# LSTM, attention and GRU on eight cores: sweep state buffers, placement of base products and VectorE orders

## The diff under test

GRU sweep 9 writes its states to `g_h_at_base`, so the scan of sweep 10 no longer waits for `base_ready`, and ScalarE makes the copy `h_base` two steps later. TensorE does the experts' base products one step earlier each. The GRU's sums of changes are taken in sweeps 11 and 12 instead of 12 and 13, ahead of the scan of their step; the LSTM's keep their sweeps and go ahead of the input product. The three zero products a step are left out in LSTM sweep 11. On VectorE the last `add_x` of the attention stage goes behind the GRU's first candidate share, and the two reductions of `l_d` go one to the attention stage and one to GRU step 36. GpSimd sets one more column to zero at the start.

```diff
+        g_h_at_base = sb("g_h_at_base", [128, T + 1])
...
+        def exact_states(k, rough):
+
+            return g_h_at_base if rough and k == BASE_SWEEP else g_h
...
-        ALL_AT = {(-4, 0): 1, (-4, 2): 2, (-3, 1): 3, (-3, 3): 4}
-        ALL_COUNT = [1, 3, 3, 4]
+        L_ALL_AT, L_ALL_COUNT = [(-4, 0), (-4, 2), (-3, 1), (-3, 3)], [1, 3, 2, 4]
+        G_ALL_AT, G_ALL_COUNT = [(-5, 1), (-5, 3), (-4, 0), (-4, 2)], [3, 1, 4, 2]
...
-            for x in l_d + g_d + g_rough + [l_h, g_h, l_all_d, g_all_d]:
+            for x in l_d + g_d + g_rough + [l_h, g_h, g_h_at_base, l_all_d, g_all_d]:
...
-                act.activation(h_base[:, :], g_h[:, bass.ds(at + 1, CH)], ACT.Copy).then_inc(base_ready, 1)
+                act.activation(h_base[:, :], g_h_at_base[:, bass.ds(at + 1, CH)], ACT.Copy).then_inc(base_ready, 1)
...
-            BASE_AT = (BASE_SWEEP + 1) * NCH + 1
+            BASE_AT = (BASE_SWEEP + 1) * NCH + 3
...
+                        if rough and (before - LSTM_SWEEPS, i) in L_ALL_AT:
+
+                            dve.wait_ge(l_guess_ready, nth(s - LAG, k0, max(1, rough)))
+                            dve.tensor_tensor(l_all_d[:, i * CH + 1:(i + 1) * CH + 1], l_guess(i),
+                                              l_rough[(rough - 1) % 3][:, i * CH + 2:(i + 1) * CH + 2],
+                                              ALU.subtract).then_inc(l_all_d_ready, 1)
                     if s < n:
...
-                            if rough and (before - LSTM_SWEEPS, i) in ALL_AT:
-
-                                dve.tensor_tensor(l_all_d[:, i * CH + 1:(i + 1) * CH + 1], l_guess(i),
-                                                  l_rough[(rough - 1) % 3][:, i * CH + 2:(i + 1) * CH + 2],
-                                                  ALU.subtract).then_inc(l_all_d_ready, 1)
                             dve.tensor_tensor(change, state, l_guess(i), ALU.subtract).then_inc(l_d_ready, 1)
...
-                add_x(3)
+                return lambda: add_x(3)
...
-                        keep, new, h = g_keep, g_share(j), g_h
+                        keep, new, h = g_keep, g_share(j), exact_states(k, rough)
...
-                    if rough and s == (BASE_SWEEP + 1) * NCH:
-                        dve.wait_ge(base_ready, 1)
...
-                        if rough and (k - 1 - GRU_SWEEPS, j) in ALL_AT:
-
-                            dve.tensor_tensor(g_all_d[:, at], g_guess(j), g_rough[(rough - 1) % 3][:, at],
-                                              ALU.subtract).then_inc(g_all_d_ready, 1)
...
+                def sum_of_changes(s):
+
+                    k, j = k0 + s // NCH, s % NCH
+                    at = slice(j * CH + 1, (j + 1) * CH + 1)
+                    dve.wait_ge(g_guess_ready, nth(s, k0, max(1, rough)))
+                    dve.tensor_tensor(g_all_d[:, at], g_guess(j), g_rough[(rough - 1) % 3][:, at],
+                                      ALU.subtract).then_inc(g_all_d_ready, 1)
 
                 for s in range(n + 2):
                     if s < n and 0 < k0 + s // NCH < rough:
                         reset_state(s)
+                    if rough and ((s - 2) // NCH - 1 - GRU_SWEEPS, (s - 2) % NCH) in G_ALL_AT:
+                        sum_of_changes(s - 2)
                     if 0 <= s - 2 < n:
                         new_state(s - 2)
...
-            attention(([gu_first], [gu_negative, gu_remainder, own_offset], [x_plus_bias]))
+            last_x = attention(([lstm_changes(0), gu_first], [gu_negative, gu_remainder, own_offset], [x_plus_bias]))
...
-                beside={2 * NCH + 1: gu_second, 3 * NCH + 1: gu_third, (GRU_ROUGH + 1) * NCH: lstm_changes(0),
-                        (GRU_ROUGH + 2) * NCH: lstm_changes(1)})
+                beside={1: last_x, 2 * NCH + 1: gu_second, 3 * NCH + 1: gu_third, (GRU_ROUGH + 1) * NCH: lstm_changes(1)})
...
-                            pe.wait_ge(l_all_d_ready, ALL_COUNT[j])
+                            pe.wait_ge(l_all_d_ready, L_ALL_COUNT[j])
...
-                        for _ in range(FILL if rough and k < LSTM_SWEEPS - 1 else 0):
+                        for _ in range(FILL if rough and k < LSTM_SWEEPS - 2 else 0):
...
-                u = s - ((BASE_SWEEP + 2) * NCH + 1) + IN_LOOP[0]
+                u = s - (BASE_SWEEP + 2) * NCH + IN_LOOP[0]
...
-                            pe.wait_ge(g_all_d_ready, ALL_COUNT[j])
+                            pe.wait_ge(g_all_d_ready, G_ALL_COUNT[j])
```

More of the change, by code:

```diff
@@ L505, in gru @@
                     if k >= max(1, rough):
-                        states = g_rough[(k - 1) % 3] if rough and k == rough else g_h
+                        states = g_rough[(k - 1) % 3] if rough and k == rough else exact_states(k - 1, rough)
                         pool.wait_ge(g_r_ready, nth(s, k0, 1))
@@ L973, in state_change @@
                     at = slice(j * CH + 1, (j + 1) * CH + 1)
+                    h = exact_states(k, rough)
                     dve.wait_ge(g_h_ready, s + 1)
@@ L976, in state_change @@
                         dve.wait_ge(g_guess_ready, nth(s, k0, max(1, rough)))
-                        if rough and (k - 1 - GRU_SWEEPS, j) in ALL_AT:
-                            dve.tensor_tensor(g_all_d[:, at], g_guess(j), g_rough[(rough - 1) % 3][:, at],
-                                              ALU.subtract).then_inc(g_all_d_ready, 1)
-                        dve.tensor_tensor(g_d[k % 2][:, at], g_h[:, at], g_guess(j), ALU.subtract).then_inc(g_d_ready, 1)
-                    else:
-                        dve.tensor_copy(g_d[k % 2][:, at], g_h[:, at]).then_inc(g_d_ready, 1)
+                        dve.tensor_tensor(g_d[k % 2][:, at], h[:, at], g_guess(j), ALU.subtract).then_inc(g_d_ready, 1)
+                    else:
+                        dve.tensor_copy(g_d[k % 2][:, at], h[:, at]).then_inc(g_d_ready, 1)
+                def sum_of_changes(s):
[4 more added lines that the diff above has]
+                                      ALU.subtract).then_inc(g_all_d_ready, 1)
                 for s in range(n + 2):
@@ L1118, in stages @@
                 barrier(dve, 0)
-                attention()
+                attention()()
                 barrier(dve, 1)
```

## The program it belongs to

```python
# LSTM over 512 tokens, hidden size 128, first state = cond, first cell = 0
z = x_t @ Wx + b + h @ Wh
i, f, o, g = sigmoid(ai), sigmoid(af), sigmoid(ao), tanh(ag)
c = f * c + i * g
h = o * tanh(c)
# banded attention without softmax, span 32, then layer norm
q, k, v = split(h_all @ W_qkv + b_qkv)
out = ((q @ k.T) / sqrt(128 * 32) * band_mask) @ v
x = x + layer_norm(out) * ln_w + ln_b
# GRU over 512 tokens, with the condition as a constant input
z = sigmoid(x_t @ W_z + h @ U_z + vz)
r = sigmoid(x_t @ W_r + h @ U_r + vr)
hh = tanh(x_t @ W + (r * h) @ U + vh)
h = (1 - z) * h + z * hh
# 8 experts (128 -> 256 -> 128, relu), the two best by softmax gate
x = x + sum_e gate_topk[e] * (relu(h_all @ W1[e] + b1[e]) @ W2[e] + b2[e])
```

## Baseline

| what | before |
|---|---|
| time, median of 3 (lowest to highest) | 121.12 us (121.04 to 121.2) |
| the profiled execution: time, span of its slowest core | 121.11 us, 119.4 us |
| spans of the eight cores | 119.1 to 119.4 us |
| mean granted clock of TensorE | 1.0 on every core |
| TensorE busy | 107.7 us (90%), 1141 products |
| VectorE busy | 107.8 us (90%), 426 instructions |
| ScalarE busy | 98.2 us (82%), 441 instructions |
| GpSimd busy | 32.7 us (27%), 91 instructions |
| chain that ended last, by engine | TensorE 36%, ScalarE 27%, VectorE 24%, issue 9% |
| products on `warm_rhs`, all | 71, 14.3 us busy, mean 319 ns |
| reductions of `l_d` in the GRU loop | 2, mean 414 ns |
| VectorE busy in 52 to 57 us (attention) | 3.90 us |

### Its profile

How to read it: one execution, slowest core, us unless ns; L and a number is a source line. 1 busy time by engine, 2 the same in 40 slices (tenths; PEclk the granted TensorE clock), 3 DMA queues, 4 the chain that set the end, 5 groups by cost and what they waited for, 6 DMA issues and landing times.

```text
span 119.4 us, 3703 instructions; the slowest of 8 cores (119.1 to 119.4 us)
## 1 busy us (share of the span) xinstructions
PE 107.7 (90%) x1141; PEld 87.0 (73%) x1141; DVE 107.8 (90%) x426; ACT 98.2 (82%) x441; POOL 32.7 (27%) x91
## 2 busy tenths in 40 slices
PE   4999999999899999999998887889987999999992
PEld 1379789899556689879874444549775899988881
DVE  2989999999999999997789998999997999998883
ACT  4198899989999998996699999999986999773720
POOL 7810100001546454514300000004443544441000
PEclk9999999999999999999999999999999999999999
DMA  2527323323230000000000000000000000000001
GB/s 49 160 82 251 94 73 118 86 71 114 96 91 1 0 5 0 3 3 5 0 0 0 5 0 5 0 0 5 0 0 0 3 5 0 3 0 0 8 0 30
DMA packets 4103, 4.08 MB, mean 34 GB/s; under 512 B 232, under 2 KB 3696, under 8 KB 4080
## 3 DMA queue, kind: packets, MB, share of 16 engines
q1 hardware_dynamic: 3936, 3.74, 10.0%
q10 hardware_dynamic: 144, 0.08, 0.5%
HBM read 3.76 MB, written 0.07 MB: 32 GB/s over the span
## 4 chain that ended last, share of the span: by engine, by line
PE 36%; ACT 27%; DVE 24%; issue 9%; POOL 2%; DVEq 0%; POOLq 0%; ACTq 0%
PE ps L1131 35%; ACT l_tc L538 5%; DVE g_rough L966 4%; ACT l_ifo L548 3%; DVE l_c L779 3%; ACT l_ifo L552 3%; DVE g_h L966 3%; ACT l_ifo L551 2%; DVE g_new L942 2%; ACT ps L544 2%; DVE ps L948 2%; ACT g_rz L603 2%; ACT g_rz L606 2%; DVE pick_gate L710 2%; ACT g_rz L607 2%
## 5 line engine op out<-in xcount | busy, mean ns | idle before, releaser
L488 POOL TENSOR_TENSOR l_h<-l_ifo,l_tc 128x128 f32<-128x128 f32 x26 | 12.0, 463 | 26.0 <-ACT l_tc L538 26.0
L538 ACT ACTIVATE l_tc<-l_c 128x128 f32<-128x128 f32 (+1 forms) x52 | 16.5, 316 | 0.8 <-DVE l_c L779 0.3
L1131 PE MATMUL ps<-warm_rhs 128*128 128x256 bf16 (+2 forms) x71 | 14.3, 319 | 1.5 <-POOL warm_rhs L442 1.5
L508 POOL TENSOR_TENSOR g_rh<-g_r,g_h 128x128 f32<-128x128 f32 x24 | 10.9, 456 | 13.0 <-ACT g_r L603 13.0
L1131 PE MATMUL ps<-g_rough,gu_lead 128*128 128x128 f16 x64 | 11.1, 223 | 3.3 <-DVE g_rough L966 1.0
L966 DVE TENSOR_TENSOR_SCAN g_rough<-g_rz,g_rough,g_new 128x128 f16<-128x128 f16 x24 | 11.9, 497 | 0.6 <-ACT g_rz L607 0.3
L548 ACT ACTIVATE l_ifo<-ps 128x384 f16<-128x384 f32 x24 | 11.5, 478 | 0.0
L1131 PE MATMUL ps<-g_rh,rest 128*128 128x128 f32 x56 | 11.2, 282 | 0.0
L1131 PE MATMUL ps<-l_rough,wh_lead 128*128 128x128 f16 x96 | 10.8, 221 | 0.3 <-DVE l_rough L740 0.2
L552 ACT ACTIVATE l_ifo<-ps 128x256 f32<-128x256 f32 x28 | 11.1, 395 | 0.0
L1131 PEld LDWEIGHTS ps<-g_rough,gu_lead 128*128 128x128 f16 x64 | 5.5, 97 | 7.5 <-DVE g_rough L966 7.1
(11 more groups left out here) (207 smaller groups left out, 376.0 us busy)
## 6 DMA issues: line engine op xcount, KB each, us to landing
w<-in_W SPq DMA_DIRECT2D x8, 256.0 KB
rest<-in_rest SPq DMA_DIRECT2D x1, 768.0 KB, 5.4
wx_x<-in_wx_x SPq DMA_DIRECT2D x1, 320.0 KB, 3.8
wh<-in_Wh SPq DMA_DIRECT2D x1, 256.0 KB, 2.8
wx_x<-in_wx_x SPq DMA_DIRECT2D x1, 192.0 KB, 3.8
small<-in_small ACTq DMA_DIRECT2D x1, 80.0 KB, 3.5
out<-sums SPq DMA_DIRECT2D x1, 64.0 KB, 1.6
b<-in_b SPq DMA_DIRECT2D x1, 4.0 KB
```

The source lines that it names most:

```text
L488: pool.tensor_tensor(l_h[:, j * CH + 1:(j + 1) * CH + 1], l_ifo[:, j, 2, :], l_tc[:, j, :], ALU.mult).then_inc(l_exact_h_ready, 1)
L508: pool.tensor_tensor(g_rh[k % 2][:, j, :], g_r[:, j, :], states[:, j * CH:(j + 1) * CH], ALU.mult).then_inc(g_exact_rh_ready, 1)
L538: act.activation(tc[:, i, :], l_c[:, i * CH:(i + 1) * CH], ACT.Tanh).then_inc(l_tc_ready, 1)
L1131: return pe.matmul(out_, lhsT, rhs, start=start, stop=True, skip_group_check=True)
```

## Timing with the edit

| | before | after |
|---|---|---|
| time, median (lowest to highest) | 121.16 us (121.04 to 122.65), 8 runs | 119.31 us (119.19 to 119.52), 8 runs |
| span of the profiled execution, slowest core | 119.4 us | 117.6 us |
| span of core 2, which is read below | 119.4 us | 117.4 us |
| TensorE busy, products | 107.7 us, 1141 | 105.8 us, 1129 |
| VectorE busy, instructions | 107.8 us, 426 | 106.9 us, 426 |

The account below looks back on a forecast made before the run. The cost was placed on paths that hand over every half sweep or so, with LSTM sweep 11 bound by TensorE. 0.9 + 0.7 + 0.2 + 0.25 + 0.1 + 0.1 = 2.25 us off 121.12 gives 118.9 us, range 118.2 to 119.8.

Parts of the forecast that it names:

- Zero products: LSTM sweep 11: without them the step falls from TensorE's 1.05 us to ScalarE's 0.83 us; four steps give 0.9 us.
- The order of the LSTM's sums: LSTM loop on VectorE: moving `l_all_d` ahead of the input product adds next to nothing.
- TensorE's clock: LSTM sweep 11 and attention stage: granted clock should hold, as eight correction products a step remain; a fall means 121.4 us.
- The wait for the base state: Start of GRU sweep 10: own buffer and later copy remove VectorE's 0.71 us idle time, giving 0.7 us.
- The reduction out of the GRU loop: One 0.41 us reduction of `l_d` moves into the attention stage's idle time on VectorE; partly on the path, 0.2 us.
- Sums of changes of the GRU: Last GRU sweeps: the last `g_all_d`, 0.30 us, lies in the chain; two steps of sums moved earlier give 0.25 us.
- Base products: Product taken out of the last GRU sweep's first step comes back at sweep 11's first step: about 0.1 us.
- The deferred last product of the attention stage: Deferred `add_x(3)` lets the first GRU candidate share go ahead: 0 to 0.2 us, taken as 0.1.
- the shortfall would come from TensorE's own time: Whole loop: after each removed stall it runs into TensorE's own time a little earlier, the likelier, partial shortfall; no size given.

## Afterwards

### Why the prediction was nearly right, and where it missed

The prediction was 118.9 us, in a range of 118.2 to 119.8, and faster with a chance of 0.94. The kernel took 119.31 us against 121.16: 1.85 us less, where the sum said 2.25.

The main cause of the measured outcome is two larger gains and three small ones. First, 0.8 us in the LSTM: sweep 11 was bound by TensorE, and its zero products are left out, while VectorE's sums of changes no longer stand in front of the changes that TensorE waits for. With the zero products alone put back the kernel took 120.06 us, and its trace was 0.64 us longer from sweep 10 to 12; the sums give another 0.15 us before that stretch. Second, 0.63 us in the last GRU sweeps come from where the GRU's sums of changes and the experts' base products stand: with the sums put back the kernel took 120.16 us, with the base products put back 119.59 us. Third, at the start of GRU sweep 10 the wait for the copy of the base state went, 0.83 us, but 0.7 us of it came back as pauses of VectorE; with this part alone undone the kernel took 119.51 us, so its net worth is 0.1 to 0.2 us. The rest is the reduction that left the GRU's loop, 0.22 us, and a step of GRU sweep 4 that became 0.15 us shorter.

Step by step:

- Zero products, forecast 0.9 us: right in mechanism, too large in size. The forecast was that TensorE sets the pace at 1.05 us a step and ScalarE takes over at 0.83 us. TensorE's four steps took 4.21 us before (43.51 to 47.72) and 3.57 us after (43.25 to 46.82), 0.89 us each, so 0.64 us were gained.
- The order of the LSTM's sums, forecast to add next to nothing: this step failed. It is worth 0.15 us by itself (sweep 9 took 3.52 us in place of 3.67). And with the old order, in the kernel before with only the zero products left out and the base state in a buffer of its own, sweeps 10 to 12 gained 0.32 us in place of 0.64, because a sum of 0.29 us in front of a change of the state stood in the chain as soon as TensorE did not. The chain of the kernel before had already passed through these sums, in two places, in order of time:

```profile
39.84 0.15 DVE l_all_d L764
...
41.51 0.15 DVE l_all_d L764
```

- TensorE's clock, forecast to hold: the granted clock stayed at 1.0, its upper level. TensorE was still busy for 3.68 of the 4.00 us from 43.5 to 47.5 in the kernel after, with eight correction products a step.
- The wait for the base state, forecast 0.7 us: this is the step that failed most. The wait itself was sized about rightly, the first scan of sweep 10 came 0.83 us earlier. But VectorE then stood for 0.37 us before its next instruction, and for another 0.36 us in front of the last scan of the GRU, and the trace names no other engine for either. A single wait more on VectorE at the start of the program, already met, removed both and brought the time to 119.09 us, while 22 more moved the later one two steps ahead and left only 0.07 us to be seen of the earlier one. So these pauses hang on the place of an instruction in VectorE's stream. The wait that the change removes is itself an instruction of VectorE: from there on its stream is one shorter, and both pauses come out from behind a running operation. With one wait added they were hidden again, although the own buffer stayed. In the kernel after, a transfer of 8 KB on an instruction queue starts 1.06 and 1.1 us after the two pauses begin; with 22 more waits the two transfers started 1.37 and 1.47 us earlier. So they belong to VectorE's stream, and the change to the next block of instructions is the likely cause. That it is what holds VectorE is inferred from these times; no run changed it alone. The Trainium skill, "Runtime: NRT & Kernel Launch", section "Instruction fetch mechanics", says that instructions are refilled in blocks and that the cost of crossing a boundary is "mostly hidden". The traces agree where an operation of VectorE was running, as at both places in the kernel with one more wait; where none was, 0.37 us showed.
- The reduction out of the GRU loop, forecast 0.2 us: measured 0.22 us. From the last LSTM scan to the last scan of the first GRU sweep, the stretch into which it went, the kernel took 10.23 us against 10.19, so next to nothing was lost there.
- Sums of changes of the GRU, forecast 0.25 us: this term was too small. With them alone put back, the last sweeps took 0.53 us longer in the trace. The forecast priced only the last sum, which lay in the chain. Half of the loss (0.26 us) arose before the last sweep, in a stretch that the chain of the kernel before gave wholly to TensorE:

```profile
92.70 13.48 PE ps L1131 x131
```

- Base products, forecast 0.1 us: with them alone put back, 0.16 us in the trace, 0.28 us in the time. Each product holds TensorE's stream for 0.22 us. At the first step of the last sweep that costs 0.23 us; at the first step of sweep 11, where the product now stands, 0.07 us. Sums and base products together make 0.63 us, nearly what the two make alone.
- The deferred last product of the attention stage, forecast 0.1 us: nothing is left of it in the trace. The first GRU scan came 0.28 us earlier, and VectorE's wait for the next sweep's reset gate on ScalarE took that back. No run undid this part alone.
- The 0.15 us in GRU sweep 4 were not forecast, and nothing in the diff explains them by data. That step too changed with the count of VectorE's instructions (0.90 us after, 1.05 before, 0.64 with 22 more waits).

The forecast that the shortfall would come from TensorE's own time was wrong. With the wait for the base state undone, the stretch behind it took the same 15.9 us: TensorE took nothing up. By the trace, the own buffer gave 0.6 us less than forecast and the LSTM and the attention stage 0.1 us less each, while the GRU's sums and base products gave 0.3 us and the step of sweep 4 0.15 us more. That the total came within 0.4 us is in part luck, as these misses cancel in part.

### What to carry to other kernels

In a finely stepped loop a removed wait is also a removed instruction, and one instruction more or less can bring pauses of the instruction stream to light or hide them. Here one wait more took 0.2 us off and 22 more added 0.2 us, so a difference of 0.2% to 0.3% between two variants can be that and nothing else; a harmless wait added at an idle place shows it. A short operation in front of the one that another engine waits for can cost its time even inside a stretch that the chain gives to that other engine, so it is best put behind it or a sweep earlier.

### What the hardware showed that was not expected

VectorE paused for 0.36 to 0.41 us at certain places of its instruction stream. The trace labelled this "issue" or put it down to an operation that had already ended. In the kernel after they lay before a candidate share at 90.42 us and before the scan at 107.94 us of core 2. With one wait more at the start of the program both were gone, and a pause ended in LSTM sweep 12, at 49.62 us. In the kernel after, a window of 0.7 us from 90.9 us holds a single transfer, this one:

```profile
q14 instruction: 1, 0.01, 3.7%
```

It starts at 91.08 us, 1.06 us after the first pause begins. With 22 waits more at the start of the program it starts at 89.71 us, and the 8 KB transfer behind the second pause at 107.16 us in place of 108.63.
